# Fourth powers taken on ScalarE in a two-layer audio tower: squared numerators, and a reciprocal of the denominators by square, arctangent and level

## Chip, core and metric

One core of a Trainium2 chip runs the whole program in one launch. The metric is device microseconds of that core; the table below gives three runs and the profiled execution. Matrix products run on TensorE (PE), the long element-wise products on VectorE (DVE) and GpSimd (POOL), copies out of PSUM and functions on ScalarE (ACT), transfers are issued by SyncE (SP).

## The reference, cut to what matters

A convolution makes tokens (8 batches of 256 tokens, 128 channels). Layer 0 then has a Fourier attention (8 heads of 16), a switch of 16 experts, layer 1 an ordinary attention and a mixture of 8 experts. The change lies in the Fourier attention:

```python
diff = q[:, :, :, None, :] - k[:, :, None, :, :]
near0 = jnp.abs(diff) < 1e-08
safe = jnp.where(near0, 1.0, diff)
s = jnp.where(near0, R, jnp.sin(R * safe) / safe)
score = jnp.prod(s, axis=-1)
a4 = score ** 4
attn = a4 / (jnp.sum(a4, axis=-1, keepdims=True) + EPS)
out = jnp.einsum('bhqk,bhkd->bhqd', attn, v)
```

For each head, 256 x 256 scores are a product over 16 lanes of sines (the numerator) divided by a product of 16 differences (the denominator); the weight is the fourth power of the quotient. The normaliser is carried by a column of ones beside `v`, so any constant factor of the weights nearly cancels.

## The kernel before

All engines run fixed programs, written in the order in which they execute, with semaphores between them. The first 1070 us or so are a pipeline over 64 heads (8 batches of 8). A **slot** is half a head (128 of the 256 keys), 128 slots in all, some 7.4 us each; a batch is 16 slots, called slot 0 to 15 here. Head `i` is slots `2i` and `2i+1`. Beside the heads, each batch brings side steps, put by hand at certain slots (`side`): the convolution and normalisation of a later batch, its `q` and `k` with sines and cosines, and for an earlier batch the projection, the gate and the expert.

For each slot PE fills eight chunks in PSUM (`fill`, L1463): four of sines (n0, nA, nB, nC) and four of differences (d0, dA, dB, dC), each 128 x 1024. ACT copies n0 and d0 to SBUF (`first_num` L755, `first_den` L748), DVE multiplies the other six on (`times_num` L1085, `times_den` L1092). PSUM has three pairs of banks for the eight chunks, so a fill waits until the chunk before it in its pair was taken. PE's order in a slot is dC, nA, nC, `attend` (L1475), d0, dA, dB, nB, n0.

POOL takes over per head in `quotient(i)` when DVE has finished dC of the head's second slot. It folds 1024 to 512 columns in halves (`fold` L464), multiplies denominators and numerators by a scale (L491, L495), and folds again to 256 keys a half: `den_f` and `num_f` (128 x 512). The scale is a near reciprocal that ACT makes from the bits of the folded denominator (`near_reciprocal` L762), in the even slot that follows; after it `den_f` is close to 1. `score(i-1)` on POOL (L470, L473) then multiplies `num_f` by a cubic estimate of `1/den_f`: ACT makes its two factors, `line` (`make_line` L779) and `bowl` (`make_bowl` L770, L773), POOL multiplies them on. ACT squares the quotient twice (`first_square` L785, `second_square` L791) into `weight4`, which `attend` uses two slots later.

ACT's order in a slot `u` is: `first_num(u+1)`; in even slots `near_reciprocal`, in odd slots `make_line` and the first step of `make_bowl`; side steps; `first_den(u+1)`; in odd slots the last step of `make_bowl`; in even slots the two squares; `copy_av`; more side steps. POOL's order in `quotient(i)` is: fold denominators, `score(i-1)`, fold numerators, side steps, scale and fold denominators, scale and fold numerators.

Three side steps matter below. In slot 1 of a batch (from the third batch on) ACT runs one exponential (`gate_exp` L643), which needs another activation table than the sines of slot 9 (`sines` L599): a table load stands before each. In slot 13 ACT keeps a transposed batch (`keep_turned` L567) behind `make_bowl`, and PE's `attend` waits for it, since both use one bank. In slots 5 and 6 DVE runs two TENSOR_SCALAR steps with SBUF operands alone, `divide_o` (L950) and `clip_args` (L933).

After the heads, layer 1 runs in ticks (`tick`); the last head's steps (`slot` beyond 127, `score(63)`) are interleaved with the first three ticks, and POOL's first product there is `share_out` (L511).

Of the kernel before, what the change touches and what calls it, by code (L numbers as in the profile page):

```python
# [6 lines left out]
ALU = mybir.AluOpType  # L7
# [8 lines left out]
P = 128  # L16
# [5 lines left out]
NHEAD = B * H  # L22
# [23 lines left out]
LINE, BOWL, FLOOR, GAIN = 1.0305907726287842, -0.5152953863143921, 0.2652903199195862, 14.196002006530762  # L46
# [25 lines left out]
def build(nc, x, conv_w, conv_b, w_qk, w_v, w_proj, b_proj, param_r, gate0_w, gate0_b, exp0_w, exp0_b,  # L72
          wq1, wk1, wv1, wo1, gate1_w, gate1_b, w1, b1, w2, b2, q_rows, ident_in, out):
    with ExitStack() as ctx:
# [37 lines left out]
        r_pow = sb("r_pow", [P, 4])  # L112
# [40 lines left out]
        num_f, den_f, line, bowl = (head[:, i] for i in range(4))  # L153
        cubic_col = sb("cubic_col", [P, 3])
        score2 = sb("score2", [P, 2, L])
# [65 lines left out]
        bowl_made = sem("bowl_made"); line_made = sem("line_made"); num_line_done = sem("num_line_done")  # L221
        num_f_done = sem("num_f_done")
        ratio_ready = sem("ratio_ready"); sq_done = sem("sq_done"); w4_ready = sem("w4_ready")
# [167 lines left out]
        def _(pool):  # L391
# [10 lines left out]
            nc.gpsimd.memset(cubic_col[:, 0:1], LINE).then_inc(consts_set, 1)  # L402
            nc.gpsimd.memset(cubic_col[:, 1:2], BOWL).then_inc(consts_set, 1)
            nc.gpsimd.memset(cubic_col[:, 2:3], FLOOR).then_inc(consts_set, 1)
# [61 lines left out]
            def score(i):  # L466

                pool.wait_ge(line_made, i + 1)
                pool.wait_ge(num_f_done, i + 1)
                nc.gpsimd.tensor_tensor(line, num_f, line, ALU.mult).then_inc(num_line_done, 1)  # L470
                pool.wait_ge(num_line_done, i + 1)
                pool.wait_ge(bowl_made, 2 * i + 2)
                nc.gpsimd.tensor_tensor(bowl, line, bowl, ALU.mult).then_inc(ratio_ready, 1)  # L473

            def quotient(i):
# [6 lines left out]
                if i:  # L482
                    score(i - 1)
                pool.wait_ge(taken["nC"], 2 * i + 2)
                wait(pool, num_f_done, i)
                fold(num8, num[j], 2 * L).then_inc(num8_done, 1)
                side(2 * i + 2)
# [41 lines left out]
        def _(act):  # L529
# [12 lines left out]
            act.wait_ge(s_rpow, 4)  # L542
# [222 lines left out]
            def make_bowl(i, part):  # L765

                if part == 0:
                    act.wait_ge(den_f_done, i + 1)
                    wait(act, sq_done, i)
                    nc.scalar.activation(bowl, den_f, ACT.Square, bias=cubic_col[:, 1:2]).then_inc(bowl_made, 1)  # L770
                else:
                    act.wait_ge(bowl_made, 2 * i + 1)
                    nc.scalar.activation(bowl, bowl, ACT.Identity, bias=cubic_col[:, 2:3]).then_inc(bowl_made, 1)  # L773

            def make_line(i):

                act.wait_ge(den_f_done, i + 1)
                wait(act, ratio_ready, i)
                nc.scalar.activation(line, den_f, ACT.Identity, bias=cubic_col[:, 0:1], scale=-1.0).then_inc(line_made, 1)  # L779

            def first_square(i):

                act.wait_ge(ratio_ready, i + 1)
                wait(act, w4_ready, i)
                nc.scalar.activation(score2[:, :, :], bowl, ACT.Square, scale=r_pow[:, 3:4]).then_inc(sq_done, 1)  # L785

            def second_square(i):

                act.wait_ge(sq_done, i + 1)
                wait(act, av_done, 2 * i - 2)  # L790
                nc.scalar.activation(weight4[i % 2][:, :, :], score2[:, :, :], ACT.Square).then_inc(w4_ready, 1)  # L791
# [7 lines left out]
            def slot(u):  # L799
# [919 lines left out]
```

## Time and profile before

| | us |
|---|---|
| three runs | 1381.76, 1377.23, 1378.16 (median 1378.16) |
| the profiled execution, its time | 1377.2 |
| its span, first to last instruction | 1375.4 |
| busy: PE, DVE | 1080.5 (79%), 1109.4 (81%) |
| busy: ACT, POOL | 804.0 (58%), 1081.3 (79%) |
| granted clock | 1.0 in every slice |

Busy shares are means over the whole span. In the forty slices of the page POOL and DVE show 9 tenths or more from the third slice to the thirty-first, and ACT 5 to 7. Instructions of one engine overlap by some 0.1 us at their ends, so busy times add up to a little more than the time that passes. In rows of the timeline the columns are start, length, engine, line, operation, output and inputs, and in brackets the idle time before it with what ended it.

### The profile page before, as it was taken

What the parts mean: (1) busy time and instruction counts of PE and PEld (TensorE: products, weight loads), DVE (VectorE), ACT (ScalarE), POOL (GpSimd) and SP (SyncE); (2) the same over time, 40 slices, a digit from 0 to 9 for tenths busy, and PEclk for the clock granted to TensorE, in tenths of its full rate; (3) what the DMA queues carried; (4) which work ended last, traced back from release to release, by engine and by line L of the source; (5) the groups of instructions that cost most, each with busy time, mean ns of one, the idle gap of its engine ahead of it and who ended that gap; (6) DMA issues with size and microseconds to landing.
All of it is one profiled execution on the core that took longest, in us unless ns stands there. A gap on an engine that the chain in (4) does not pass through costs nothing.

```text
span 1375.4 us, 17452 instructions
## 1 busy us (share of the span) xinstructions
PE 1080.5 (79%) x4820; PEld 522.7 (38%) x4820; DVE 1109.4 (81%) x1440; ACT 804.0 (58%) x1481; POOL 1081.3 (79%) x858
## 2 busy tenths in 40 slices
PE   3567877778778777777787787767787999999998
PEld 2112322233233223322332232223333666666676
DVE  1599899989989998999899999999896565664343
ACT  2266567656666665667566667656655665653333
POOL 3299999999999999999999999999999655541000
PEclk9999999999999999999999999999999999999999
DMA  3321101110020011001100210110000000000000
GB/s 102 92 74 57 38 18 30 46 30 24 24 60 24 15 58 34 24 21 48 28 26 23 58 27 15 42 45 25 15 0 3 1 1 3 1 1 1 9 8 16
DMA packets 56165, 40.17 MB, mean 29 GB/s; under 512 B 10116, under 2 KB 47598, under 8 KB 56070
## 3 DMA queue, kind: packets, MB, share of 16 engines
q1 hardware_dynamic: 55464, 38.76, 10.1%
q8 instruction: 39, 0.64, 0.2%
q14 instruction: 56, 0.46, 0.1%
q10 hardware_dynamic: 606, 0.31, 0.1%
HBM read 22.26 MB, written 16.78 MB: 28 GB/s over the span
## 4 chain that ended last, share of the span: by engine, by line
PE 46%; issue 15%; DVE 15%; ACT 13%; POOL 9%; SPq 1%; DMA 0%; DVEq 0%; ACTq 0%; POOLq 0%
PE pair L1463 14%; DVE num L1085 6%; PE pair L1475 6%; DVE den L1092 6%; ACT den L748 5%; PE pair L1624 4%; PE pair L1612 4%; ACT num L755 3%; PE pair L1437 2%; PE pair L1302 2%; POOL eight L491 2%; PE pair L1559 2%; PE pair L1532 2%; PE pair L1518 2%; POOL head L464 1%
## 5 line engine op out<-in xcount | busy, mean ns | idle before, releaser
L1463 PE MATMUL pair<-q_op,k_op 25*128 25x512 bf16 (+1 forms) x2048 | 543.3, 605 | 237.5 <-DVE den L1092 84.7
L1092 DVE SCALAR_TENSOR_TENSOR den<-pair,den 128x1024 f32<-128x1024 f32 x384 | 468.5, 1220 | 56.4 <-ACT den L748 26.6
L1085 DVE SCALAR_TENSOR_TENSOR num<-pair,num 128x1024 f32<-128x1024 f32 x384 | 457.7, 1211 | 15.6 <-PE pair L1463 15.6
L1463 PEld LDWEIGHTS pair<-q_op,k_op 25*128 25x128 bf16 (+1 forms) x2048 | 100.5, 101 | 569.7 <-DVE num L1085 178.7
L755 ACT ACTIVATE num<-pair 128x1024 f32<-128x1024 f32 x128 | 130.9, 1023 | 177.5 <-PE pair L1463 177.5
L748 ACT ACTIVATE den<-pair 128x1024 f32<-128x1024 f32 x128 | 130.8, 1022 | 166.8 <-PE pair L1463 166.6
L464 POOL TENSOR_TENSOR head<-eight 128x512 f32<-128x512 f32 x128 | 162.8, 1272 | 10.0
L464 POOL TENSOR_TENSOR eight<-den 128x1024 f32<-128x1024 f32 x64 | 150.8, 2356 | 12.3 <-DVE den L1092 11.8
L1475 PEld LDWEIGHTS pair<-v_ext,weight 128*128 128x128 f32 x512 | 118.3, 320 | 89.6 <-issue 89.4
L491 POOL TENSOR_TENSOR eight<-eight 128x1024 f32<-128x1024 f32 x64 | 151.0, 2359 | 1.2 <-ACT eight L762 1.2
L464 POOL TENSOR_TENSOR eight<-num 128x1024 f32<-128x1024 f32 x64 | 150.9, 2357 | 0.0
L495 POOL TENSOR_TENSOR eight<-eight 128x1024 f32<-128x1024 f32 x64 | 150.8, 2356 | 0.0
L1475 PE MATMUL pair<-v_ext,weight 128*128 128x17 f32 x512 | 130.9, 377 | 17.1 <-ACT nrm_t_ffn L567 14.7
L1233 DVE SCALAR_TENSOR_TENSOR h<-pair,eight,h 128x128 f32<-128x128 f32 x128 | 36.1, 345 | 74.9 <-PE pair L1624 74.9
L473 POOL TENSOR_TENSOR head<-head 128x512 f32<-128x512 f32 x64 | 81.3, 1270 | 6.4 <-ACT head L773 1.8
L470 POOL TENSOR_TENSOR head<-head 128x512 f32<-128x512 f32 x64 | 81.3, 1271 | 0.0
L511 POOL TENSOR_TENSOR num<-num,row_rec 128x1024 f32<-128x1024 f32 x21 | 39.7, 1893 | 46.6 <-DVE row_rec L1122 46.6
L762 ACT ACTIVATE eight<-eight,recip_col 128x1024 uint32<-128x1024 int32 x64 | 73.0, 1140 | 0.9 <-POOL eight L464 0.9
L851 ACT ACTIVATE hid<-pair,b_sb 128x512 f32<-128x512 f32 x64 | 42.8, 687 | 51.6 <-PE pair L1612 51.2
L1612 PE MATMUL pair<-head,w_sb 128*128 128x512 f32 x128 | 63.2, 604 | 4.1 <-ACT hid L851 4.1
L1624 PEld LDWEIGHTS pair<-w_sb,hid 128*128 128x128 f32 x512 | 61.3, 192 | 12.1 <-issue 10.4
L1624 PE MATMUL pair<-w_sb,hid 128*128 128x128 f32 x512 | 62.8, 276 | 0.0
(211 smaller groups left out, 1477.6 us busy)
## 6 DMA issues: line engine op xcount, KB each, us to landing
k_op<-k_trig SPq DMA_DIRECT2D x128, 48.0 KB
q_op<-q_trig SPq DMA_DIRECT2D x256, 24.0 KB
q_trig<-piece SPq DMA_DIRECT2D x24, 128.0 KB, 1.9
k_trig<-piece SPq DMA_DIRECT2D x24, 128.0 KB, 1.9
k_op<-k_pieces SPq DMA_DIRECT2D x126, 12.0 KB
q_op<-q_pieces SPq DMA_DIRECT2D x126, 12.0 KB
q_pieces<-piece SPq DMA_DIRECT2D x24, 64.0 KB, 1.7
k_pieces<-piece SPq DMA_DIRECT2D x24, 64.0 KB, 1.7
```

Of the source, the lines that this page charges most:

```text
L464: return nc.gpsimd.tensor_tensor(dst, src[:, :, 0:n], src[:, :, n:2 * n], ALU.mult)
L470: nc.gpsimd.tensor_tensor(line, num_f, line, ALU.mult).then_inc(num_line_done, 1)
L491: nc.gpsimd.tensor_tensor(den8, den8, scale_f, ALU.mult).then_inc(den_scaled, 1)
L495: nc.gpsimd.tensor_tensor(num8, num8, scale_f, ALU.mult).then_inc(num_scaled, 1)
L748: nc.scalar.activation(den[u // 2 % 2][:, u % 2, :], pair[PAIR["d0"]][:, :], ACT.Copy, scale=LANE_SCALE).then_inc(act_done["d0"], 1)
L755: nc.scalar.activation(num[u // 2 % 2][:, u % 2, :], pair[PAIR["n0"]][:, :], ACT.Copy, scale=LANE_SCALE).then_inc(act_done["n0"], 1)
L1085: nc.vector.scalar_tensor_tensor(n, pair[PAIR[c]][:, :], 1.0, n, ALU.mult, ALU.mult).then_inc(taken[c], 1)
L1092: nc.vector.scalar_tensor_tensor(d, pair[PAIR[c]][:, :], 1.0, d, ALU.mult, ALU.mult).then_inc(taken[c], 1)
L1463: mm = nc.tensor.matmul(a[:, t * 512:(t + 1) * 512], k_op[j][r:r + ROWS[s], lane, par * P:(par + 1) * P], q_op[j][r:r + ROWS[s], :, lane, ...
L1475: mm = nc.tensor.matmul(bank[ATTEND][:, t * (DH + 1):(t + 1) * (DH + 1)], weight4[i % 2][:, kt, t * P:(t + 1) * P], v_ext[:, i, kt, :], st ...
L1612: nc.tensor.matmul(bank[n % 3][:, :], w1_sb[:, m // 2, m % 2 * P:(m % 2 + 1) * P], all_t[:, g * 512:(g + 1) * 512], start=True, stop=True) ...
L1624: mm = nc.tensor.matmul(bank[(3, 6)[k % 2]][:, t * C:(t + 1) * C], hid[n % 4][:, t * P:(t + 1) * P], w2_sb[:, n % (2 * E1), :], start=(f = ...
```

## The change

In the heads, the quotient is no longer formed before the fourth power. ACT squares the numerators twice (`power_num`, the gain in the second) and makes an estimate of the denominator's inverse fourth power by three steps, each on the result of the one before (`invert`: a square about a middle, an arctangent, a level added). POOL multiplies the two and writes `weight4`. The denominators' and numerators' folds, the scale and everything else stay. `score2` and five semaphores go, two come.

```diff
             def score(i):
 
-                pool.wait_ge(line_made, i + 1)
-                pool.wait_ge(num_f_done, i + 1)
-                nc.gpsimd.tensor_tensor(line, num_f, line, ALU.mult).then_inc(num_line_done, 1)
-                pool.wait_ge(num_line_done, i + 1)
-                pool.wait_ge(bowl_made, 2 * i + 2)
-                nc.gpsimd.tensor_tensor(bowl, line, bowl, ALU.mult).then_inc(ratio_ready, 1)
+                pool.wait_ge(inv4_step, 3 * i + 3)
+                pool.wait_ge(num4_step, 2 * i + 2)
+                wait(pool, av_done, 2 * i - 2)
+                nc.gpsimd.tensor_tensor(weight4[i % 2][:, :, :], num4, inv4, ALU.mult).then_inc(w4_ready, 1)
 
             def quotient(i):
...
                 fold(den8, den[j], 2 * L).then_inc(den8_done, 1)
-                if i:
-                    score(i - 1)
                 pool.wait_ge(taken["nC"], 2 * i + 2)
                 wait(pool, num_f_done, i)
                 fold(num8, num[j], 2 * L).then_inc(num8_done, 1)
+                if i:
+                    score(i - 1)
                 side(2 * i + 2)
...
-            def make_bowl(i, part):
-
-                if part == 0:
+            def invert(i, step):
+
+                if step == 0:
                     act.wait_ge(den_f_done, i + 1)
-                    wait(act, sq_done, i)
-                    nc.scalar.activation(bowl, den_f, ACT.Square, bias=cubic_col[:, 1:2]).then_inc(bowl_made, 1)
+                    wait(act, w4_ready, i)
+                    nc.scalar.activation(inv4, den_f, ACT.Square, bias=fit_col[:, 0:1]).then_inc(inv4_step, 1)
+                elif step == 1:
+                    act.wait_ge(inv4_step, 3 * i + 1)
+                    nc.scalar.activation(inv4, inv4, ACT.Arctan, bias=fit_col[:, 1:2], scale=SLOPE).then_inc(inv4_step, 1)
                 else:
-                    act.wait_ge(bowl_made, 2 * i + 1)
-                    nc.scalar.activation(bowl, bowl, ACT.Identity, bias=cubic_col[:, 2:3]).then_inc(bowl_made, 1)
-
-            def make_line(i):
-
-                act.wait_ge(den_f_done, i + 1)
-                wait(act, ratio_ready, i)
-                nc.scalar.activation(line, den_f, ACT.Identity, bias=cubic_col[:, 0:1], scale=-1.0).then_inc(line_made, 1)
-
-            def first_square(i):
-
-                act.wait_ge(ratio_ready, i + 1)
-                wait(act, w4_ready, i)
-                nc.scalar.activation(score2[:, :, :], bowl, ACT.Square, scale=r_pow[:, 3:4]).then_inc(sq_done, 1)
-
-            def second_square(i):
-
-                act.wait_ge(sq_done, i + 1)
-                wait(act, av_done, 2 * i - 2)
-                nc.scalar.activation(weight4[i % 2][:, :, :], score2[:, :, :], ACT.Square).then_inc(w4_ready, 1)
+                    act.wait_ge(inv4_step, 3 * i + 2)
+                    nc.scalar.activation(inv4, inv4, ACT.Identity, bias=fit_col[:, 2:3]).then_inc(inv4_step, 1)
+
+            def power_num(i, step):
+
+                if step == 0:
+                    act.wait_ge(num_f_done, i + 1)
+                    wait(act, w4_ready, i)
+                    nc.scalar.activation(num4, num_f, ACT.Square).then_inc(num4_step, 1)
+                else:
+                    act.wait_ge(num4_step, 2 * i + 1)
+                    nc.scalar.activation(num4, num4, ACT.Square, scale=r_pow[:, 4:5]).then_inc(num4_step, 1)
...
                 if odd and 0 <= u - 3 < 2 * NHEAD:
-                    make_line((u - 3) // 2)
-                    make_bowl((u - 3) // 2, 0)
+                    for step in range(3):
+                        invert((u - 3) // 2, step)
                 side(u, 1)
...
                 if odd:
                     if 0 <= u - 3 < 2 * NHEAD:
-                        make_bowl((u - 3) // 2, 1)
+                        for step in range(2):
+                            power_num((u - 3) // 2, step)
                     side(u, 2)
-                if even and 0 <= u - 4 < 2 * NHEAD:
-                    first_square((u - 4) // 2)
-                    second_square((u - 4) // 2)
```

The rest of the diff renames constants and their columns, and raises the gain one power of R higher (one more step on a 128 x 1 column at the start).

On POOL, one head before (a head without side steps; L464 are folds, L491 and L495 the scalings, L470 and L473 the score of the head before):

```order
L464 TENSOR_TENSOR eight<-den 128x1024
L470 TENSOR_TENSOR head<-head 128x512
L473 TENSOR_TENSOR head<-head 128x512
L464 TENSOR_TENSOR eight<-num 128x1024
L491 TENSOR_TENSOR eight<-eight 128x1024
L464 TENSOR_TENSOR head<-eight 128x512
L495 TENSOR_TENSOR eight<-eight 128x1024
```

And the same head of the changed program, whose lines stand one to three lower (L463 are folds, L470 the product that writes the weights):

```order
L463 TENSOR_TENSOR eight<-den 128x1024
L463 TENSOR_TENSOR eight<-num 128x1024
L470 TENSOR_TENSOR weight_1<-head 128x512
L488 TENSOR_TENSOR eight<-eight 128x1024
L463 TENSOR_TENSOR head<-eight 128x512
L492 TENSOR_TENSOR eight<-eight 128x1024
```

One product of 128 x 512 is gone, and the other stands behind the numerators' first fold instead of ahead of it.

On ACT, slots 1 and 2 of the third batch before (L755 and L748 are the copies of n0 and d0, L779, L770 and L773 line and bowl, L643 the gate's exponential, L762 the near reciprocal, L785 and L791 the squares):

```order
L755 ACTIVATE num<-pair 128x1024
L779 ACTIVATE head<-head,cubic_col 128x512
L770 ACTIVATE head<-head,cubic_col 128x512
L748 ACTIVATE den<-pair 128x1024
L773 ACTIVATE head<-head,cubic_col 128x512
L628 COPY v_ext<-pair 128x8x16
L643 ACT_TABLE_LOAD
L643 ACTIVATE ex,sm<-lg,sm 1x16
L755 ACTIVATE num<-pair 128x1024
L762 ACTIVATE eight<-eight,recip_col 128x1024
L560 ACTIVATE nrm_in<-h,lnw_in 128x128 x2
L748 ACTIVATE den<-pair 128x1024
```

In the changed program, from the copy of d0 in slot 1 to the copy of d0 in slot 3 (L752 and L745 are the copies of n0 and d0, L780 and L783 the numerators' squares, L640 the exponential, L759 the near reciprocal, L767, L770 and L773 the three steps of `invert`):

```order
L745 ACTIVATE den<-pair 128x1024
L780 ACTIVATE head<-head 128x512
L783 ACTIVATE head<-head,r_pow 128x512
L625 COPY v_ext<-pair 128x8x16
L640 ACT_TABLE_LOAD
L640 ACTIVATE ex,sm<-lg,sm 1x16
L752 ACTIVATE num<-pair 128x1024
L759 ACTIVATE eight<-eight,recip_col 128x1024
...
L767 ACTIVATE head<-head,fit_col 128x512
L770 ACT_TABLE_LOAD
L770 ACTIVATE head<-head,fit_col 128x512
L773 ACTIVATE head<-head,fit_col 128x512
L745 ACTIVATE den<-pair 128x1024
```

An odd slot has three steps instead of two ahead of the copy of d0 and two instead of one behind it; the squares of the even slots are gone. Twelve table loads become 21: six new ones stand ahead of the arctangent in slot 3 of the third to the eighth batch, three stand among the first ticks of layer 1.

## Rows read from the trace of the kernel before

**Rows 1.** The page, part 1: busy us, share of the span, instructions.

```profile
PE 1080.5 (79%) x4820; PEld 522.7 (38%) x4820; DVE 1109.4 (81%) x1440; ACT 804.0 (58%) x1481; POOL 1081.3 (79%) x858
```

**Rows 2.** The waits, whole span: who waited for whom, us in total, times, longest.

```profile
DVE den L1092 <- ACT den L748: 26.6, 26, 2.9
...
ACT head L779 <- POOL head L464: 22.6, 20, 2.4
...
POOL eight L464 <- DVE den L1092: 11.8, 10, 1.8
```

**Rows 3.** Timeline of POOL, two rows of one head in the fifth batch.

```profile
611.20 2.36 POOL L464 TENSOR_TENSOR eight<-den 128x1024 f32<-128x1024 f32 x1 [1.76 <-DVE den L1092]
...
618.41 2.35 POOL L491 TENSOR_TENSOR eight<-eight 128x1024 f32<-128x1024 f32 x1
```

**Rows 4.** The page, part 5: the first product of the score, all heads.

```profile
L470 POOL TENSOR_TENSOR head<-head 128x512 f32<-128x512 f32 x64 | 81.3, 1271 | 0.0
```

**Rows 5.** Timeline of ACT, fifth batch, rows from slots 6 to 9.

```profile
598.90 1.14 ACT L762 ACTIVATE eight<-eight,recip_col 128x1024 uint32<-128x1024 int32 x1
...
616.53 1.14 ACT L762 ACTIVATE eight<-eight,recip_col 128x1024 uint32<-128x1024 int32 x1
...
620.50 0.71 ACT L785 ACTIVATE score<-head,r_pow 128x512 f32<-128x512 f32 x1
621.24 0.63 ACT L791 ACTIVATE weight<-score 128x512 f32<-128x512 f32 x1
...
627.00 1.02 ACT L748 ACTIVATE den<-pair 128x1024 f32<-128x1024 f32 x1 [1.42 <-PE pair L1463]
...
628.65 1.28 ACT L599 ACT_TABLE_LOAD   x1
...
630.58 0.58 ACT L622 CAST piece<-pair 128x512 bf16<-128x512 f32 x1
```

**Rows 6.** Timeline of ACT, sixth batch, rows from slots 1 and 3.

```profile
694.89 1.00 ACT L755 ACTIVATE num<-pair 128x1024 f32<-128x1024 f32 x1
...
704.08 0.71 ACT L770 ACTIVATE head<-head,cubic_col 128x512 f32<-128x512 f32 x1
706.20 1.02 ACT L748 ACTIVATE den<-pair 128x1024 f32<-128x1024 f32 x1 [1.42 <-PE pair L1463]
```

**Rows 7.** Timeline of DVE, rows of slots 6, 9 and 13, and of slot 3 after.

```profile
601.38 2.16 DVE L933 TENSOR_SCALAR prep<-prep 128x512 f32<-128x512 f32 x1
...
631.20 0.69 DVE L940 SCALAR_TENSOR_TENSOR prep<-pair,piece 128x512 f32<-128x512 f32 x1 [0.24 <-ACT piece L622]
...
660.70 2.55 DVE L1092 SCALAR_TENSOR_TENSOR den<-pair,den 128x1024 f32<-128x1024 f32 x2 [2.15 <-ACT den L748]
...
707.33 2.55 DVE L1092 SCALAR_TENSOR_TENSOR den<-pair,den 128x1024 f32<-128x1024 f32 x2
```

**Rows 8.** Timeline of ACT, slot 13 of the second, fifth and seventh batch.

```profile
275.16 0.72 ACT L779 ACTIVATE head<-head,cubic_col 128x512 f32<-128x512 f32 x1 [2.00 <-POOL head L464]
...
656.15 0.72 ACT L779 ACTIVATE head<-head,cubic_col 128x512 f32<-128x512 f32 x1 [1.23 <-POOL head L464]
...
657.39 0.36 ACT L567 ACTIVATE nrm_t_ffn<-pair 128x256 f32<-128x256 f32 x1
...
910.12 0.72 ACT L779 ACTIVATE head<-head,cubic_col 128x512 f32<-128x512 f32 x1 [2.08 <-POOL head L464]
```

**Rows 9.** Two lines of DVE: lengths in ns (least, median, most), first and last start.

```profile
L950 DVE TENSOR_SCALAR o_den<-o_raw x8: 328/1124/1246, 212.0 to 1091.5; 128x16 f32<-128x16 f32 x8
...
L933 DVE TENSOR_SCALAR prep<-prep x8: 426/2160/2421, 25.5 to 855.4; 128x512 f32<-128x512 f32 x8
```

**Rows 10.** Timeline of POOL beside DVE's L933 of the fifth batch.

```profile
600.90 2.35 POOL L491 TENSOR_TENSOR eight<-eight 128x1024 f32<-128x1024 f32 x1
603.33 1.34 POOL L464 TENSOR_TENSOR head<-eight 128x512 f32<-128x512 f32 x1
```

**Rows 11.** Timeline of POOL, its first product of layer 1.

```profile
1068.32 1.89 POOL L511 TENSOR_TENSOR den<-den,row_rec 128x1024 f32<-128x1024 f32 x1
```

More of the change, by code:

```diff
@@ L45 @@
 NEAR_RECIP = float(0x7EB50000)
-LINE, BOWL, FLOOR, GAIN = 1.0305907726287842, -0.5152953863143921, 0.2652903199195862, 14.196002006530762
+MIDDLE, SLOPE, SHIFT, LEVEL, GAIN = -0.814098596572876, 11.079343795776367, -2.322369337081909, 1.2343480587005615, 6.795773983001709
 ATTN_EPS = 1e-6
@@ L111, in build @@
         r_col = sb("r_col", [P, 1])
-        r_pow = sb("r_pow", [P, 4])
+        r_pow = sb("r_pow", [P, 5])
         h = sb("h", [P, NT, C])
@@ L152, in build @@
         head = sb("head", [P, 4, 2, L])
-        num_f, den_f, line, bowl = (head[:, i] for i in range(4))
-        cubic_col = sb("cubic_col", [P, 3])
-        score2 = sb("score2", [P, 2, L])
+        num_f, den_f, inv4, num4 = (head[:, i] for i in range(4))
+        fit_col = sb("fit_col", [P, 3])
         weight4 = [sb(f"weight4_{i}", [P, 2, L]) for i in range(2)]
@@ L220, in build @@
         den_scaled = sem("den_scaled"); num_scaled = sem("num_scaled"); den_f_done = sem("den_f_done")
-        bowl_made = sem("bowl_made"); line_made = sem("line_made"); num_line_done = sem("num_line_done")
+        inv4_step = sem("inv4_step"); num4_step = sem("num4_step")
         num_f_done = sem("num_f_done")
-        ratio_ready = sem("ratio_ready"); sq_done = sem("sq_done"); w4_ready = sem("w4_ready")
+        w4_ready = sem("w4_ready")
         av_done = sem("av_done"); av_copied = sem("av_copied")
@@ L401, in _ @@
             nc.gpsimd.memset(recip_col[:, :], -NEAR_RECIP).then_inc(consts_set, 1)
-            nc.gpsimd.memset(cubic_col[:, 0:1], LINE).then_inc(consts_set, 1)
-            nc.gpsimd.memset(cubic_col[:, 1:2], BOWL).then_inc(consts_set, 1)
-            nc.gpsimd.memset(cubic_col[:, 2:3], FLOOR).then_inc(consts_set, 1)
+            nc.gpsimd.memset(fit_col[:, 0:1], MIDDLE).then_inc(consts_set, 1)
+            nc.gpsimd.memset(fit_col[:, 1:2], SHIFT).then_inc(consts_set, 1)
+            nc.gpsimd.memset(fit_col[:, 2:3], LEVEL).then_inc(consts_set, 1)
             for j in range(NOP):
@@ L541, in _ @@
             act.wait_ge(consts_set, 10)
-            act.wait_ge(s_rpow, 4)
+            act.wait_ge(s_rpow, 5)
             def two(a):
@@ L896, in _ @@
             dve.wait_ge(s_w2, nW[1])
-            for n in range(4):
+            for n in range(5):
                 a = r_col[:, 0:1] if n == 0 else r_pow[:, n - 1:n]
@@ L900, in _ @@
                     dve.wait_ge(s_rpow, n)
-                nc.vector.scalar_tensor_tensor(r_pow[:, n:n + 1], a, GAIN if n == 3 else 1.0, a, ALU.mult,
+                nc.vector.scalar_tensor_tensor(r_pow[:, n:n + 1], a, GAIN if n == 4 else 1.0, a, ALU.mult,
                                                ALU.mult).then_inc(s_rpow, 1)
```

## The prediction

> **What bounds it now.** I read the page first, then the waits, then the timelines of POOL, ACT and DVE side by side through one batch. By busy time DVE and POOL are equal over the span [rows 1]; inside the heads both are nearly full. The waits say who holds whom: ACT stood 22.6 us behind POOL's folds in 20 places, POOL 11.8 us behind DVE in 10, DVE 26.6 us behind ACT's copies of d0 in 26 [rows 2]. So POOL has almost no idle time, and yet it rarely holds anybody: it falls behind DVE, catches up in DVE's heavy slot 6 (there it waits 1.76, [rows 3]), and falls behind again. The reader should see two loops of nearly the same length: POOL's, and the one of PE, ACT and DVE (fill d0, copy it, multiply, fill the next). Taking work off POOL is worth only what POOL hands to the second loop; work added on ACT is charged where the second loop has no slack.
>
> **POOL.** One product of 1.27 goes in each of 64 heads [rows 4], 81 us in all. Of this next to nothing is on the path by itself, because DVE's loop goes on at its pace. Part turns into a wait at once: POOL now reaches the scaling after two folds and one product, 2.36 + 2.36 + 1.27 = 6.0 us after its start, where it was 7.2 (618.41 against 611.20, [rows 3]). The near reciprocal ends at 616.53 + 1.14 = 617.67, 6.5 after that start [rows 5], so POOL stands 0.5 us for ACT and gains 0.7 to 0.8 a head, enough to be on time for DVE nearly always.
>
> **ACT, odd slots.** A step on the result of the one before starts 0.74 after it (620.50 to 621.24, [rows 5]), an independent one some 0.61, since it is 0.71 long (704.08, [rows 6]) and ends overlap by 0.1. Ahead of d0's copy stand three dependent steps, 0.74 + 0.74 + 0.61 = 2.09, in place of two independent ones, 1.23: +0.86. ACT waits 1.42 there for PE (627.00, [rows 5]), so in most odd slots this costs nothing; its cover is that idle time, and where other steps have used it up the 0.86 is paid. Behind the copy stand two dependent squares, some 1.28, instead of one step of 0.61: +0.65. The even slots lose 1.28, but nobody waits for ACT there. The arctangent's own length I take as that of any ACTIVATE of 128 x 512 with a bias, 0.71 (704.08, [rows 6]).
>
> Now the places where it is paid, in us.
>
> A. Slot 3 of six batches: the exponential in slot 1 has changed the table, and the arctangent's load of 1.28 (that of the sines, [rows 5]) falls between n0's copy and d0's. 0.86 + 1.28 less the idle 1.42 [rows 6] is 0.7, and DVE's product on d0 follows directly on the copy (706.20 + 1.02, then 707.33, [rows 7]). 6 x 0.7 = +4.2. Bounds: 0, if DVE has slack I don't see, and 2.14 x 6 = 12.8, if none of the 1.42 covers it.
>
> B. Slot 1: the extra 0.65 stands ahead of the table load and the exponential, and the next copy of n0 starts directly behind these, with no idle time (694.89, [rows 6]). PE's next fill waits for it. 5 x 0.65 = +3.3 (in the eighth batch the wait on POOL that goes pays for it). Bounds 0 and 6 x 0.65 = 3.9.
>
> C. Slot 9: the extra 0.65 stands ahead of the table load and the sines, whose cast ends at 630.58 + 0.58 = 631.16 [rows 5]; DVE already waits 0.24 for it (631.20, [rows 7]). 5 batches with a load there, +3.3. Bounds 0 and 3.3.
>
> D. Slot 13: PE's `attend` waits for ACT's copy at 657.39, which stood behind a wait on POOL of 1.23 [rows 8], and DVE loses 2.15 [rows 7]. In six batches that wait was 2.00, four times some 1.23, and 2.08, together 9.0 [rows 8]. It goes, and 6 x 0.86 = 5.2 comes: -3.8. Bounds: -9.0, if the three steps hide, and +5.2, if POOL is still late.
>
> E. DVE's two TENSOR_SCALAR steps. L933 takes 426 ns when POOL is idle at the start of the program, and 2160 in the median [rows 9]. In the fifth batch it starts at 601.38 and ends at 603.54, just behind POOL's scaling (600.90 + 2.35 = 603.25), and POOL's next fold is stretched to 1.34 [rows 10]. So such a step of DVE waits until POOL's running instruction is over; L950, on 16 columns a partition, takes 1124 in place of 328 for the same reason [rows 9]. The Trainium skill, "Advanced Engine Details and Errata", section "VectorE Performance Modes", says that GpSimd and two-port Vector instructions block each other; the trace agrees, with these numbers. If POOL is idle when L950 comes, L950 is short and DVE reaches L933 earlier; but L933 then waits for the scaling, which can't start before the near reciprocal is out (598.90 + 1.14 = 600.04, [rows 5], against 600.90 today), so both together give about 1.0 a batch. 7 x 1.0 = -7.0. Bounds: -7 x (2.16 + 1.12 - 0.43 - 0.33) = -17.6, if both always find POOL idle, and +7.4, if L950 comes just behind POOL's first fold and waits out 2.36 in place of 1.12 in six batches.
>
> F. The end. POOL's first product of layer 1 starts at 1068.32 [rows 11], right behind the last head; POOL is one product (1.27) sooner there. Against it ACT has three new loads among the ticks, 3.8, and `power_num` of the last head brings a wait that was not there: ACT stands for POOL's last fold, with the exponentials of the third tick queued behind it. Most of this lies in ACT's idle time; I take -0.5, between -1.3 and +3.8.
>
> **Sum.** 4.2 + 3.3 + 3.3 - 3.8 - 7.0 - 0.5 = -0.5. The profiled execution took 1377.2, so it would take 1376.7; the median of the runs lies 1.0 above it, which would make 1377.7. I say 1377. A measurement of this kernel can tell about 0.3%, 4.1 us, from no change. So the forecast is: POOL's 81 us vanish into idle time, and the time stays.
>
> **Rivals.** *POOL is the bound after all* (faster). For it: its row of tenths is full, and many waits of ACT on POOL that I count as covered stand in stretches where POOL never rests. If all 22.6 us [rows 2] come back instead of the 9.0 in D, another 13.6 go: 1363; if half, 1370. I take 1368. Against it: DVE shows no idle time behind most of them, only 26.6 behind ACT's copies in all.
>
> *L950 loses its turn* (slower). POOL now waits at the end of slot 5 for the same dC behind which L950 stands. If POOL's fold starts first, L950 waits out 2.36 instead of 1.12, the scaling and L933 come no sooner, and E turns from -7.0 into 0 to +7.4: 1384 to 1391, taken as 1384, with A to C unpaid. It is decided by who starts first there. Against it: L950 starts as soon as dC leaves DVE, and at 600.90 and 603.33 [rows 10] the waiting DVE step got in ahead of POOL's next instruction.
>
> *A switch of tables costs more than its load* (slower). As a mechanism here: after each of nine new loads ACT would also stand for the length of an ACTIVATE, 0.71 [rows 6], which makes 6.4 us and 1383. The trace speaks against it: the load at 628.65 [rows 5] is over at 629.93, and a whole sine of 128 x 512 still fits ahead of the cast at 630.58. The Trainium skill, "ScalarE: Activation LUTs", section "What ACT_TABLE_LOAD costs", gives 1283 ns and a drain of some 1380 ns for every switch; the load agrees, the drain doesn't show here, and by it an estimate would be nine times 1.38, or 12.4 us more.
>
> *The product that goes only becomes a wait of POOL* (the change doesn't relieve anything). If the near reciprocal came as late as 7.2 us after POOL's start, POOL's head would be as long as before, D and E would give nothing and A to C stay: 1377.2 + 10.8 = 1388. The row says 6.5.
>
> **Chances.** Forecast 0.54, its own range 1370 to 1384 (A, B and C together may be 4 less, E 7 less or more): 0.33 within 0.3%, 0.13 faster, 0.08 slower. POOL the bound 0.24, all faster. L950 loses its turn 0.14, tables 0.03, POOL's new wait 0.05, all slower. So faster 0.37, same 0.33, slower 0.30. The range of 1365 to 1387 takes in the larger part of the first two rivals and leaves out some 0.1 on either side.
>
> **What would show it.** Right: POOL's busy time falls by 81 us to about 1000 and its idle time stands behind ACT's near reciprocal and DVE's dC; ACT waits for POOL in few places; DVE waits some 0.7 more for ACT in slot 3 of six batches and 0.9 instead of 0.24 for the sines' cast; L950 falls to 0.33 and the scaling starts right behind the reciprocal. Wrong: ACT still stands behind POOL's folds, now also for `num_f`; L950 of 2.4; idle time of 1 us or more behind each table load; or DVE's idle time within the heads smaller by over 10 us.

## The result, and the profile after

| | before | after |
|---|---|---|
| median (least to most), 9 runs each, us | 1378.86 (1377.23 to 1381.76) | 1383.93 (1380.57 to 1385.12) |
| the profiled execution: time, span | 1377.2, 1375.4 | 1383.29, 1381.3 |

The ratio is 1.003 (95% interval 1.0019 to 1.0042): slower by 4 to 5 us. The forecast was 1377 and no change; the time lies inside the range of 1365 to 1387, the direction was missed.

The page of the changed kernel, part 1 (busy us, share, instructions):

```profile
PE 1083.7 (78%) x4820; PEld 521.7 (38%) x4820; DVE 1102.3 (80%) x1441; ACT 827.9 (60%) x1490; POOL 1004.2 (73%) x794
```

Beside [rows 1], POOL lost 77 us of busy time, about the 81 of its product. The waits of the changed kernel (us in total, times, longest), beside [rows 2]:

```profile
POOL eight L488 <- ACT eight L759: 51.5, 44, 3.2
...
POOL eight L463 <- DVE den L1082: 37.1, 39, 2.4
DVE den L1082 <- ACT den L745: 32.7, 32, 1.7
...
ACT head L767 <- POOL head L463: 2.0, 3, 0.9
...
ACT head L780 <- POOL head L463: 1.4, 1, 1.4
```

ACT's 22.6 us behind POOL are gone but for 3.4, and POOL's new idle time stands behind the near reciprocal (before: 1.2) and dC, both as said. But DVE, the longer loop, now waits 32.7 for ACT's copies of d0 where it was 26.6. The timeline of DVE through the fifth batch shows where; the first and the last row are the same step of two batches, so their distance is the length of a batch:

```profile
603.36 1.72 DVE L923 TENSOR_SCALAR prep<-prep 128x512 f32<-128x512 f32 x1
...
616.11 2.56 DVE L1082 SCALAR_TENSOR_TENSOR den<-pair,den 128x1024 f32<-128x1024 f32 x2 [1.19 <-ACT den L745]
...
634.29 0.69 DVE L930 SCALAR_TENSOR_TENSOR prep<-pair,piece 128x512 f32<-128x512 f32 x1 [0.90 <-ACT piece L619]
...
663.36 2.55 DVE L1082 SCALAR_TENSOR_TENSOR den<-pair,den 128x1024 f32<-128x1024 f32 x2 [1.71 <-ACT den L745]
...
698.33 0.15 DVE L973 RECIPROCAL gate<-sm 1x1 f32<-1x1 f32 x1 [0.52 <-ACT ex L640]
...
711.28 2.55 DVE L1082 SCALAR_TENSOR_TENSOR den<-pair,den 128x1024 f32<-128x1024 f32 x2 [0.78 <-ACT den L745]
...
731.47 1.72 DVE L923 TENSOR_SCALAR prep<-prep 128x512 f32<-128x512 f32 x1
```

A batch takes 128.11 in place of 126.98. The waits shown, in time order, are those of slots 7, 9, 13, 2 and 3. Slots 9 and 13 answer to [rows 7] (0.24 and 2.15). Slots 2 (where B arrived) and 3 had none. Slot 7 had 0.30, and no term of the prediction speaks of it. DVE's row there in the kernel before:

```profile
613.68 2.55 DVE L1092 SCALAR_TENSOR_TENSOR den<-pair,den 128x1024 f32<-128x1024 f32 x2 [0.30 <-ACT den L748]
```

Why slot 7 grew is in the list of the tile that ACT copies there, the transposed batch `nrm_t_o` (a line of the list gives us and times). In the kernel before:

```profile
L573 ACT COPY nrm_t_o<-pair x8: 357/358/373, 229.0 to 1103.1; 128x256 f32<-128x256 f32 x8
...
who waited for it (us, times):
  PE pair L1475: 2.4, 7
```

and in the changed kernel:

```profile
who waited for it (us, times):
  PE pair L1465: 8.7, 7
```

The timelines of ACT and of PE in that slot of the changed kernel:

```profile
610.78 0.71 ACT L767 ACTIVATE head<-head,fit_col 128x512 f32<-128x512 f32 x1
611.52 0.72 ACT L770 ACTIVATE head<-head,fit_col 128x512 f32<-128x512 f32 x1
612.27 0.72 ACT L773 ACTIVATE head<-head,fit_col 128x512 f32<-128x512 f32 x1
612.90 0.35 ACT L570 COPY nrm_t_o<-pair 128x256 f32<-128x256 f32 x1
614.99 1.02 ACT L745 ACTIVATE den<-pair 128x1024 f32<-128x1024 f32 x1 [1.73 <-PE pair L1453]
```

```profile
613.40 1.01 PE L1465 MATMUL pair<-v_ext,weight 128*128 128x17 f32 x4 [1.21 <-ACT nrm_t_o L570]
614.34 1.03 PE L1453 MATMUL pair<-q_op,k_op 10*128 10x512 bf16 x4
```

PE's `attend` stands 1.21 for ACT's copy, which stands behind the three steps of `invert`; PE's next chunk is d0, and for that ACT then stands 1.73. So ACT's idle time there is the time that PE needs for `attend` and d0, which it can begin only when ACT's copy is done. It looked like cover and was none. Two rows of ACT ahead of d0's copy show the difference, slot 7 before and slot 9 of the changed kernel:

```profile
612.56 1.02 ACT L748 ACTIVATE den<-pair 128x1024 f32<-128x1024 f32 x1 [1.73 <-PE pair L1463]
```

```profile
629.43 1.02 ACT L745 ACTIVATE den<-pair 128x1024 f32<-128x1024 f32 x1 [0.52 <-PE pair L1453]
```

In slot 9 the idle time was 1.42 [rows 5] and shrank by 0.90, about what was added: that is cover. In slot 7 it was 1.73 and is 1.73.

Summed over the batches, in us:

| place | forecast | measured, from DVE's rows |
|---|---|---|
| A, slot 3 | +4.2 | +4.5 (five times 0.78, once 0.63) |
| B, slot 1 (seen in slot 2) | +3.3 | +3.1 (six times 0.52) |
| C, slot 9 | +3.3 | +3.3 (five times 0.90 less 0.24) |
| D, slot 13 | -3.8 | -4.4 (seven batches) |
| E, two TENSOR_SCALAR steps | -7.0 | -8.5 |
| slot 7 | none | +6.2 (0.30 to 1.19 six times, 0.71 to 1.60 once) |
| F, turn to layer 1 | -0.5 | -0.3 |

The heads (all but F) sum to +4.2. DVE's matching rows stand 5.8 later at the end of the heads (1049.10 to 1054.89); the remaining 1.6 lie in small waits that I have not assigned. The end of the span is 5.9 later.

### The profile page after: what moved, and what is told of

Same layout as the page of the kernel before. It is cut to its first block, busy times and chain, and to the rows that moved or that the text cites. A ratio compares the mean times of both kernels' runs of the same rounds, so it can differ in the third digit from the quotient of the medians.

```text
span 1381.3 us, 17209 instructions
## 1 busy us (share of the span) xinstructions
PE 1083.7 (78%) x4820; PEld 521.7 (38%) x4820; DVE 1102.3 (80%) x1441; ACT 827.9 (60%) x1490; POOL 1004.2 (73%) x794
## 4 chain that ended last, share of the span: by engine, by line
PE 44%; DVE 19%; issue 19%; ACT 14%; POOL 2%; SPq 1%; DMA 0%; DVEq 0%; ACTq 0%; POOLq 0%
PE pair L1453 13%; DVE num L1075 9%; DVE den L1082 8%; PE pair L1465 5%; ACT den L745 5%; PE pair L1614 4%; PE pair L1602 4%; PE pair L1292 3%; PE pair L1427 2%; ACT num L752 2%; PE pair L1549 2%; PE pair L1522 2%; PE pair L1508 2%; PE pair L1322 1%; PE pair L1562 1%
## 5 line engine op out<-in xcount | busy, mean ns | idle before, releaser
L1082 DVE SCALAR_TENSOR_TENSOR den<-pair,den 128x1024 f32<-128x1024 f32 x384 | 468.6, 1220 | 62.1 <-ACT den L745 32.7
L752 ACT ACTIVATE num<-pair 128x1024 f32<-128x1024 f32 x128 | 130.9, 1022 | 201.1 <-PE pair L1453 201.1
L745 ACT ACTIVATE den<-pair 128x1024 f32<-128x1024 f32 x128 | 130.7, 1021 | 131.7 <-PE pair L1453 131.5
L488 POOL TENSOR_TENSOR eight<-eight 128x1024 f32<-128x1024 f32 x64 | 150.7, 2354 | 51.6 <-ACT eight L759 51.5
L463 POOL TENSOR_TENSOR eight<-den 128x1024 f32<-128x1024 f32 x64 | 150.9, 2358 | 37.1 <-DVE den L1082 37.1
L463 POOL TENSOR_TENSOR head<-eight 128x512 f32<-128x512 f32 x128 | 162.9, 1273 | 10.0
L463 POOL TENSOR_TENSOR eight<-num 128x1024 f32<-128x1024 f32 x64 | 150.8, 2356 | 6.6 <-DVE num L1075 4.0
L470 POOL TENSOR_TENSOR weight<-head 128x512 f32<-128x512 f32 x64 | 81.4, 1272 | 0.5 <-issue 0.4
L759 ACT ACTIVATE eight<-eight,recip_col 128x1024 uint32<-128x1024 int32 x64 | 73.0, 1140 | 0.0
L1292 PE MATMUL pair<-conv_w_sb,xs 128*128 128x128 f32 (+1 forms) x160 | 49.1, 464 | 15.7 <-POOL piece L440 8.6
```

Source lines behind the costliest of these rows:

```text
L463: return nc.gpsimd.tensor_tensor(dst, src[:, :, 0:n], src[:, :, n:2 * n], ALU.mult)
L488: nc.gpsimd.tensor_tensor(den8, den8, scale_f, ALU.mult).then_inc(den_scaled, 1)
L745: nc.scalar.activation(den[u // 2 % 2][:, u % 2, :], pair[PAIR["d0"]][:, :], ACT.Copy, scale=LANE_SCALE).then_inc(act_done["d0"], 1)
L752: nc.scalar.activation(num[u // 2 % 2][:, u % 2, :], pair[PAIR["n0"]][:, :], ACT.Copy, scale=LANE_SCALE).then_inc(act_done["n0"], 1)
L1082: nc.vector.scalar_tensor_tensor(d, pair[PAIR[c]][:, :], 1.0, d, ALU.mult, ALU.mult).then_inc(taken[c], 1)
L1292: nc.tensor.matmul(o, xs[j][0:rows, u * P + 2 * t:u * P + 2 * t + P], conv_w_sb[0:rows, t, :], start=(t == 0), stop=False)
```

## The experiments

Each ratio is to the kernel before, run on the same chip. Differences to the changed kernel are between medians of runs that did not stand side by side; by the ratios some of them come out up to 2 us smaller. **e1** moves ACT's copy of o (and in the eighth batch one copy of layer 1 that stands at the same place):

```diff
+                early = u < 2 * NHEAD and u % UB == 7
+                if early:
+                    side(u, 1)
                 if odd and 0 <= u - 3 < 2 * NHEAD:
                     for step in range(3):
                         invert((u - 3) // 2, step)
-                side(u, 1)
+                if not early:
+                    side(u, 1)
```

> The changed kernel, but in slot 7 of each batch ACT keeps the transposed batch o ahead of the three steps of invert instead of behind them. Theory 1 (the forecast missed slot 7: PE's attend there waits for this copy, and DVE behind it): DVE's wait in slot 7 falls from 1.19 to 0.3 or less, which is 0.9 to 1.2 in each of seven batches, so 6 to 8 us less than the changed kernel's 1383.9: 1376 to 1378, and DVE's waits in slots 2, 3, 9 and 13 stay at 0.5, 0.8, 0.9 and 1.7. Theory 2 (the copy is only the last of several waits there, and d0's copy, which still stands behind the same three steps, holds DVE just as long): the wait moves to d0 in the same slot and the time stays within 1.5 us of 1383.9. Theory 3 (the loss is that of the tables and has nothing to do with slot 7): 1383 to 1385.

1374.79 (1371.64 to 1375.78), ratio 0.9961 (0.9946 to 0.9976). The list of `nrm_t_o` names nobody any more:

```profile
who waited for it (us, times):
busy tenths in 40 slices 0000001000100000000001000100000000000000
```

A batch is 126.85, 1.26 less, and the waits of slots 9, 13, 2 and 3 are 0.90, 1.71, 0.52 and 0.78 as in the changed kernel. DVE's wait in slot 7 went wholly, not to 0.3, so the gain is 9 us and not 6 to 8. With this one order the change is faster than the kernel before, by 0.4%.

**e2** is the reverse, in the kernel before: the third step stands ahead of the copy.

```diff
                     make_line((u - 3) // 2)
                     make_bowl((u - 3) // 2, 0)
+                    if u % UB == 7:
+                        make_bowl((u - 3) // 2, 1)
                 side(u, 1)
...
-                    if 0 <= u - 3 < 2 * NHEAD:
+                    if 0 <= u - 3 < 2 * NHEAD and u % UB != 7:
                         make_bowl((u - 3) // 2, 1)
```

> The kernel before, with one thing changed: in slot 7 of each batch the last step of make_bowl runs directly behind the first, ahead of the copy of o, so that three steps stand ahead of that copy as in the changed kernel; no table, no power, no product is changed. Theory 1 (ACT's idle time in slot 7 is PE waiting for this very copy, so nothing covers the step): DVE's wait in slot 7 grows from 0.30 to about 1.1 in seven batches, and the time from 1378.9 to 1384 or 1385. Theory 2 (as the prediction had it: the idle time covers the step): within 1.5 us of 1378.9.

1382.96 (1381.74 to 1384.89), ratio 1.0028 (1.0019 to 1.0037): 3 to 4 us more than the kernel before, theory 1, somewhat under its number; a batch is 127.75, 0.75 longer. DVE's row in that slot, and the list of `nrm_t_o` (2.4 before):

```profile
616.15 2.55 DVE L1094 SCALAR_TENSOR_TENSOR den<-pair,den 128x1024 f32<-128x1024 f32 x2 [1.05 <-ACT den L748]
```

```profile
who waited for it (us, times):
  PE pair L1477: 7.7, 7
```

No step was added, none of the new functions is in it, and the time is that of the changed kernel. The price of 0.75 (0.30 to 1.05) is that of one dependent step.

**e3** puts the function Identity in place of the arctangent. It leaves out the estimate of the inverse and with it nine table loads; the steps and their order stay:

```diff
-                    nc.scalar.activation(inv4, inv4, ACT.Arctan, bias=fit_col[:, 1:2], scale=SLOPE).then_inc(inv4_step, 1)
+                    nc.scalar.activation(inv4, inv4, ACT.Identity, bias=fit_col[:, 1:2], scale=SLOPE).then_inc(inv4_step, 1)
```

> The changed kernel with the arctangent replaced by the function Identity with the same scale and bias, which needs no table; the estimate of the inverse fourth power is left out by that, the steps and their order stay. Theory 1 (a load ahead of d0's copy in slot 3 costs about 0.78 in six batches, and nothing else hangs on the tables but some 0.5 at the end): 4 to 5.5 us less than 1383.9, so 1378.5 to 1380; table loads fall from 21 to 12, slot 7 keeps its wait of 1.19. Theory 2 (the tables are the whole loss, each of nine loads costs itself and a drain): 9 x 1.28 = 11.5 or more comes off, 1372 or less. Theory 3 (the loads hide): within 1 us of 1383.9.

1374.70 (1373.18 to 1377.11), ratio 0.9967 (0.9955 to 0.9979): 9 less than the changed kernel, where I expected 4 to 5.5. Inside the heads it is as expected: slot 3 has no wait, and DVE is 4.05 earlier by their end. The other 5.6, by the two profiles, come at the turn to layer 1, read between two of DVE's rows there. Changed kernel, then e3:

```profile
1054.89 0.15 DVE L956 SCALAR_TENSOR_TENSOR lg<-pair,gate_b_sb 1x16 f32<-1x16 f32 x1
...
1088.96 1.29 DVE L1106 TENSOR_REDUCE neg_max<-pair 128x2 f32<-128x512 f32 x2 [0.39 <-PE pair L1508]
```

```profile
1050.84 0.15 DVE L956 SCALAR_TENSOR_TENSOR lg<-pair,gate_b_sb 1x16 f32<-1x16 f32 x1
...
1079.30 1.29 DVE L1106 TENSOR_REDUCE neg_max<-pair 128x2 f32<-128x512 f32 x2 [0.39 <-PE pair L1508]
```

That stretch is 34.07 and 28.46; in the kernel before it was 34.36 (1049.10 to 1083.46). So F's small sum hides two large terms: 5.6 lost by what hangs on three loads of 1.28, and 5.9 gained, which I put down to POOL and ACT having less to do for the last heads (that part was not tried by itself). The loads cost more than their length together (3 times 1.28). PE shows where more is lost: the fourth group of eight products for layer 1's scores takes 2.09 in the changed kernel and 1.14 in e3.

```profile
1080.82 2.09 PE L1508 MATMUL pair<-prep 64*128 64x256 f32 x8
```

```profile
1072.69 1.14 PE L1508 MATMUL pair<-prep 64*128 64x256 f32 x8
```

The three groups ahead of it take 2.08 to 2.09 in both kernels, so in e3 PE becomes fast one group sooner. In the windows of the changed kernel (start and end, length, busy of PE, its weight loads, DVE, ACT and POOL, then the granted clock) the clock falls at this place:

```profile
1075.00:1080.00 5.00, 2.91 (x12) 2.37 (x13) 0.69 (x1) 4.97 (x14) 4.52 (x11) 0.72 0.00 2
1080.00:1085.00 5.00, 5.00 (x23) 3.85 (x22) 2.46 (x5) 1.72 (x7) 1.83 (x2) 0.59 0.00 0
```

PE, held up by ACT (4.97 of 5 busy, a load among it), was busy 2.91 of 5, and the granted clock fell to 0.72 and then to 0.59, most of that second stretch at the lower level of 1.2 GHz. In e3 it is 1.00 in all these stretches. But the turn is as long without the fall: in e1, which has the same three loads, the clock is 1.00 throughout, the stretch is 34.95 (1045.78 to 1080.73), and the same group is slow:

```profile
1071.70 2.09 PE L1512 MATMUL pair<-prep 64*128 64x256 f32 x8
```

So a granted clock of 1.00 in these rows does not say that PE ran its products at the faster pace. How the 5.6 divide between the loads and PE's pace was not measured.

**e4** gives POOL its product back:

```diff
+        spare = sb("spare", [P, 2 * L])
...
                 nc.gpsimd.tensor_tensor(weight4[i % 2][:, :, :], num4, inv4, ALU.mult).then_inc(w4_ready, 1)
+                if i < NHEAD - 1:
+                    nc.gpsimd.tensor_tensor(spare[:, :], num_f, den_f, ALU.mult)
```

> The changed kernel with one product of 128 x 512 added on POOL behind each of the 63 products in the heads; its result goes to a tile that nobody reads, so that POOL has as many products as before. Theory 1 (what the change gains, it gains by POOL's idle time: the two TENSOR_SCALAR steps of DVE became 1.4 shorter per batch and the wait for POOL in slot 13 went): o_den goes back to about 1.1 us and clip_args to about 2.1, POOL is late for DVE's dC again, and the time rises by 7 to 12 us to 1391 to 1396. Theory 2 (POOL's product was worth nothing, and the clips are short for another reason): within 1.5 us of 1383.9.

1393.33 (1391.33 to 1394.40), ratio 1.0095 (1.0079 to 1.011): 9.4 more than the changed kernel, so POOL's relief is worth about that here, by way of D and the smaller part of E. The two steps that share it are not the ones that I named, by the lists of both (least, median, most in ns) and DVE's row of slot 13:

```profile
L943 DVE TENSOR_SCALAR o_den<-o_raw x8: 165/165/1273, 212.1 to 1108.3; 128x16 f32<-128x16 f32 x8
...
L926 DVE TENSOR_SCALAR prep<-prep x8: 426/2140/2145, 25.6 to 866.0; 128x512 f32<-128x512 f32 x8
...
668.63 2.55 DVE L1085 SCALAR_TENSOR_TENSOR den<-pair,den 128x1024 f32<-128x1024 f32 x2 [2.48 <-ACT den L748]
```

The step on 512 columns goes back from 1.72 to 2.14 and slot 13 from 1.71 to 2.48, which is the batch's growth from 128.11 to 129.29; `o_den` stays at 165 ns, since POOL with its old load still stands idle at that moment (26.7 us behind DVE's dC, 11.8 before). So the larger part of E, that of `o_den`, does not need POOL's lost product; that the longer loop of PE, ACT and DVE gives POOL this idle time was not tried by itself.

**e5** has both copies first (e1's edit with `u % UB in (7, 13)`), **e6** the same two in the kernel before, ahead of `make_line`.

> The changed kernel with ACT's copies of the transposed batches ahead of invert's three steps in slot 7 and in slot 13. Theory 1 (both copies hold PE's attend, 8.7 us in slot 7 and 10.3 in slot 13 by the list of who waits for them): slot 7 gives the 9 us that it gave alone, slot 13's wait of DVE falls from 1.71 by about 1.0 to 1.4 in each of seven batches, so 7 to 10 more: 1365 to 1368. Theory 2 (in slot 13 the copy only reaches a PE that then waits for something else): 1374 to 1376, as with slot 7 alone.

> The kernel before with the same two copies moved ahead of make_line and make_bowl in slots 7 and 13. Theory 1 (PE's attend waits 2.4 us in slot 7 and 14.7 in slot 13 for them): 12 to 17 us less than 1379.9, so 1363 to 1368; the gain of the move then belongs to the old kernel too, and the change stays slower or equal beside it. Theory 2 (POOL, which is nearly full there, becomes the bound as soon as DVE runs faster, so that its folds and the clips take most of it back): 1372 to 1378, with more of ACT's and DVE's waits behind POOL than before.

e5 took 1363.01 (1361.56 to 1364.91), ratio 0.9891 (0.9876 to 0.9906), below its range: DVE's wait in slot 13 went wholly, and a batch is 125.27. e6 took 1367.15 (1365.75 to 1369.12), ratio 0.992 (0.9907 to 0.9934). The gain of the move belongs to the old kernel too, 11 us. The waits of e6, beside [rows 2]:

```profile
ACT head L779 <- POOL head L464: 43.7, 31, 4.0
```

POOL, full in that kernel, is late for ACT in 31 places instead of 20, and slot 13 keeps a wait of 0.77. With the copies first in both, the change is the faster one by 4 us. It does not win them in the steady part of the heads: a batch is 124.84 in e6, a little less than in e5. DVE's gate step at the start of the eighth batch and the sixth maxima of layer 1, in e5 and then in e6, show where:

```profile
919.29 0.15 DVE L960 SCALAR_TENSOR_TENSOR lg<-pair,gate_b_sb 1x16 f32<-1x16 f32 x1
...
1075.64 1.25 DVE L1110 TENSOR_REDUCE neg_max<-pair 128x2 f32<-128x512 f32 x2
```

```profile
919.33 0.15 DVE L970 SCALAR_TENSOR_TENSOR lg<-pair,gate_b_sb 1x16 f32<-1x16 f32 x1
...
1081.10 1.26 DVE L1120 TENSOR_REDUCE neg_max<-pair 128x2 f32<-128x512 f32 x2
```

Up to 919 both kernels are level; in the last batch and at the turn to layer 1 e6 falls back by 5.4 (its profiled execution is the slowest of its five). Why was not tried.

**e7** leaves slots 7 and 13 and changes the order in slots 1, 2 and 9:

```diff
+                behind = u < 2 * NHEAD and u % UB in (1, 9)
                 if odd:
-                    if 0 <= u - 3 < 2 * NHEAD:
+                    if 0 <= u - 3 < 2 * NHEAD and not behind:
                         for step in range(2):
                             power_num((u - 3) // 2, step)
                     side(u, 2)
+                if u % UB == 2 and 2 * UB < u < 2 * NHEAD:
+                    nc.scalar.activation(warm[:, :], ones[:, 0:1], ACT.Sin)
...
                 side(u, 3)
+                if behind and 0 <= u - 3:
+                    for step in range(2):
+                        power_num((u - 3) // 2, step)
                 side(u, 4)
```

> The changed kernel with two edits in ACT's order and none in slots 7 and 13: in slots 1 and 9 power_num runs behind the exponential and behind the sines' cast instead of ahead of them, and in slot 2 of the batches from the fourth on (from the third in part) a sine of one column loads the table in ACT's idle time. Theory 1 (slots 1, 3 and 9 cost what the trace says: 0.52, 0.78 and 0.66 to 0.90 of DVE's waits in a batch): 1.8 to 2.2 in five or six batches, 9 to 13 us less than 1383.9: 1371 to 1375; slot 7 keeps 1.19. Theory 2 (the sine's own load falls on the path in slot 2 instead, or power_num comes late for POOL): 1379 to 1385, with a new wait of DVE in slot 2 or of POOL before its product.

1373.94 (1371.11 to 1374.52), ratio 0.9963 (0.9951 to 0.9975): 10 less than the changed kernel, theory 1. The waits of slots 1 (as seen in 2), 3 and 9 are gone, 2.20 in all; a batch is 126.30, only 1.81 less, mostly because DVE now waits 0.59 for d0's copy in slot 2, at the place of the old wait for the exponential. The sine puts its load into ACT's idle time, and the arctangent and the sines behind it need none.

**e8** has all of these moves, e5's and e7's together.

> The changed kernel with all of these moves: both copies first in slots 7 and 13, power_num behind in slots 1 and 9, the table loaded in slot 2. Theory 1 (the terms add, since each stands in another slot): 9 for slot 7, 7 to 10 for slot 13, 9 to 13 for slots 1, 3 and 9: 1352 to 1359. Theory 2 (POOL's chain of folds, scaling and near reciprocal, with 100 us of idle time left, takes over as the bound part of the way): 1362 to 1368, with DVE waiting behind POOL (the two clips longer, ACT waiting for POOL's folds).

1354.25 (1351.22 to 1355.28), ratio 0.9823 (0.9810 to 0.9837), theory 1: a batch is 123.47, which is 4.64 less than the changed kernel, where e5 and e7 gave 2.84 and 1.81. DVE's waits behind ACT in a batch are down to two:

```profile
590.33 1.71 DVE L933 TENSOR_SCALAR prep<-prep 128x512 f32<-128x512 f32 x1
...
663.39 2.55 DVE L1092 SCALAR_TENSOR_TENSOR den<-pair,den 128x1024 f32<-128x1024 f32 x2 [0.70 <-ACT den L745]
...
686.10 2.55 DVE L1092 SCALAR_TENSOR_TENSOR den<-pair,den 128x1024 f32<-128x1024 f32 x2 [0.59 <-ACT den L745]
...
713.80 1.71 DVE L933 TENSOR_SCALAR prep<-prep 128x512 f32<-128x512 f32 x1
```

**e9 and e10** take the last head's inverse from a reciprocal on DVE, in the changed kernel and in e8; two of the three loads at the turn go.

```diff
+ROOT = 0.3735
...
             def invert(i, step):
-                if step == 0:
+                if i == NHEAD - 1:
+                    if step:
+                        act.wait_ge(inv4_step, 3 * i + step)
+                        nc.scalar.activation(inv4, inv4, ACT.Square, scale=ROOT if step == 2 else 1.0).then_inc(inv4_step, 1)
+                elif step == 0:
...
+                if u == 2 * NHEAD + 1:
+                    dve.wait_ge(den_f_done, NHEAD)
+                    dve.wait_ge(w4_ready, NHEAD - 1)
+                    nc.vector.reciprocal(inv4, den_f).then_inc(inv4_step, 1)
```

> The changed kernel; for the last head alone DVE, which waits much in that stretch, takes a reciprocal of the denominators, and ACT squares it twice (with the estimate's level at 1 as gain) in place of invert's three steps. Two of the three table loads among layer 1's first ticks go (that of the arctangent and that of the exponential behind it). Theory 1 (these loads, not the heads, hold 5.6 us of the changed kernel's time at the turn to layer 1, of which the two hold 4.2, by what the kernel without the arctangent saved there): 1379 to 1380.5, table loads 21 to 19, and the clock at 1.0 at the turn. Theory 2 (the turn to layer 1 waits for POOL's last product and not for ACT): within 1.5 us of 1383.9. Theory 3 (the reciprocal of 512 columns is so long that POOL's last product comes later than now): over 1385.

> The kernel with all moves (copies first in slots 7 and 13, power_num behind in slots 1 and 9, the table loaded early in slot 2) with the last head's reciprocal on DVE as well. Theory 1: 1.4 to 4.2 less than 1354.3, so 1350 to 1353; nothing changes inside the heads (123.5 a batch). Theory 2 (the turn doesn't wait for ACT): 1353.5 to 1355.

e9 took 1381.59 (1380.06 to 1383.23), ratio 1.0025 (1.0013 to 1.0036). Its median is 2.3 less than the changed kernel's, half of what theory 1 said, but the ratios (1.0025 and 1.003) have intervals that overlap, so the runs alone do not show a gain. The profile does at its place: the stretch of the turn is 32.07 (1054.74 to 1086.81) in place of 34.07, with the clock at 1.00 through it and PE's fourth group at 1.14. What is missing I put down to the reciprocal itself, whose length I had not had from any row; the group of that line:

```profile
L1094 DVE RECIPROCAL head<-head 128x512 f32<-128x512 f32 x1 | 3.4, 3353 | 2.1 <-POOL head L464 2.1
```

DVE's maxima of the next tick stand behind it and come 3.4 later, so part of theory 3 is true as well. e10 took 1351.75 (1351.35 to 1352.61), ratio 0.9807 (0.9794 to 0.982), in its range: the lowest median, some 26 us below the kernel before on its chip (1377.66). Its interval overlaps that of e8; at the turn its stretch is 33.17 where e8 has 35.52.

## Why the prediction was wrong

**The failed step** is in "ACT, odd slots": "in most odd slots this costs nothing; its cover is that idle time". I checked in slots 1, 3, 9 and 13 who uses the cover up, and in slot 13 even wrote that PE's `attend` waits for ACT's copy. Slot 7 has the same side step, with the same shared bank, and I did not ask what ends ACT's 1.73 there. The trace of before had it: its list of `nrm_t_o` above shows PE waiting 2.4 us in 7 places. That was the sign that this idle time was no cover, so the whole of what is added there, some 0.9, is paid, seven times: +6.2, where the sum had nothing. e2 shows it in the kernel before without any other part of the change, e1 by taking it out of the change. The miss is 6.6 (the sum said 1376.7, the profiled execution took 1383.3); the other differences nearly cancel, for A to F came out 1.8 lower than forecast, and 1.6 within the heads and 0.6 behind them are not assigned.

**POOL** was right in kind: its product's 81 us went into idle time, 51.5 of it behind the near reciprocal (44 places of 1.2, where I had 0.5 a head) and 37.1 behind dC (1.2 and 11.8 before). So "POOL is the bound" fell. e4 shows that the relief is nevertheless worth some 9 us here, by way of D and L923.

**A, B and C** hit within 0.4 each. B came at another place than I said: not through PE's next fill behind n0's copy but through DVE's gate reciprocal, which waits for the exponential itself. e7 takes all three away.

**D** was right in kind and size (-3.8, measured -4.4). e5 shows what I did not see: the copy in slot 13 can be moved ahead of the waiting steps altogether.

**E** was a little small (-7.0, measured -8.5) and divided wrongly. `o_den` fell below 0.33, to 0.165, and gives 6.0 of it; L923 gives only 2.5, for it still waits for the scaling, as said. In the fifth batch `o_den` starts at 595.48, while POOL stands for dC, as POOL's timeline shows:

```profile
593.33 1.27 POOL L463 TENSOR_TENSOR head<-eight 128x512 f32<-128x512 f32 x1
595.64 2.36 POOL L463 TENSOR_TENSOR eight<-den 128x1024 f32<-128x1024 f32 x1 [1.04 <-DVE den L1082]
```

The Trainium skill ("Advanced Engine Details and Errata", "VectorE Performance Modes") has GpSimd and two-port Vector instructions blocking each other; 165 ns beside an idle POOL, against 1124 beside a busy one [rows 9], agree. The rival in which L950 loses its turn lost by 0.16 us: POOL's fold started that much behind `o_den` (L940 in the changed kernel).

**F** was right as a sum by luck: I took the loads there as mostly hidden, and in e3's profile 5.6 go with them, against 5.9 gained where I had 1.3.

**Tables.** The load is 1283 ns, and what follows it starts at once; the timeline of ACT in slot 3 of the changed kernel:

```profile
707.50 1.28 ACT L770 ACT_TABLE_LOAD   x1
708.79 0.72 ACT L770 ACTIVATE head<-head,fit_col 128x512 f32<-128x512 f32 x1
```

The Trainium skill ("ScalarE: Activation LUTs", "What ACT_TABLE_LOAD costs") adds a drain of some 1380 ns to a switch; no row here shows one. In the heads e3 takes 0.64 off a batch, near the 0.7 that A left of the load after ACT's idle time. The 1383 of the rival on tables is near the measured time by accident: no load has idle time behind it.

## What to carry to other kernels

Before an engine's idle time is counted as cover, follow what ended it: if it waited for a neighbour that could begin only after an earlier instruction of this engine, it covers nothing. The list of who waits for each small copy behind the place where steps are added answers that. And where a change adds dependent steps to an in-order queue, put the copies that others wait for ahead of them: here that order (slots 7 and 13) is worth 19 to 21 us in the changed kernel and 11 in the old one, and the change cost 4 to 5.

## What the runs showed that was not expected

- A fixed order of small copies held the kernel more than either form of the arithmetic: e6 gains 11 us in the old kernel by the place of two copies, and up to the eighth batch it is as fast as the changed arithmetic in the same order.
- Three loads of 1.28 on ACT at the turn to layer 1 cost 5.6. The granted clock fell to 0.72 and 0.59 there in one profile and stayed at 1.00 in e1 and e4, whose turns (34.95 and 35.02) were no shorter.
- A sine of one column brings in a table with which both the sines and the arctangent run without another load (e7: no load before the sines of slot 9 and none in slot 3).
- RECIPROCAL on DVE takes 3353 ns for 128 x 512 where 128 x 16 takes 243: (3353 - 243) / 496 = 6.3 ns a column, against 1.2 us for the 1024 columns of a SCALAR_TENSOR_TENSOR.
